# Transposing softmax probabilities in 32x32 blocks on VectorE and through DRAM instead of on TensorE

### What does this kernel compute?

```python
def attention(x, w_q, w_kv, w_dense):            # b=4, s=512, GROUPS=4, HPG=4, KVC=128
    q = jnp.einsum('bsh,he->bse', x, w_q).reshape(b, sq, GROUPS, HPG, KVC)
    kv = jnp.einsum('bsh,he->bse', x, w_kv)
    k, v = jnp.split(kv, 2, axis=-1)             # each reshaped to (b, sk, GROUPS, KVC)
    scores = jnp.einsum('bqgpd,bkgd->bgqpk', q, k) * SCALE
    scores = jnp.where(causal[None, None, :, None, :], scores, -jnp.inf)
    probs = jax.nn.softmax(scores, axis=-1)
    ctx = jnp.einsum('bgqpk,bkgd->bqgpd', probs, v).reshape(b, sq, HEADS * KVC)
    return jnp.einsum('bse,eh->bsh', ctx, w_dense)

def ffn(x, W_up, W_gate, W_down):                # weights first quantised to -1, 0, 1 times a scale
    up = jnp.einsum('bsd,ed->bse', x, wu)
    gate = jnp.einsum('bsd,ed->bse', x, wg)
    return jnp.einsum('bse,de->bsd', jax.nn.silu(up) * gate, wd)

x = _layernorm(x + attention(x, ...))
x = _layernorm(x + ffn(x, ...))
```

### What does the change do?

VectorE transposes the divided probabilities itself, in 32x32 blocks, into a buffer (`turned`). The SP queue writes this to a scratch in DRAM and reads it back in four transfers, one for each block row of keys, so that keys come to lie on the partitions, with the queries in an order of four interleaved quarters. The read back lands in `pt_lo`; ScalarE copies it as the high part (from SBUF, where it was from PSUM before), and GpSimd subtracts for the low part in place (VectorE before). The values product of head n moves from the turn of head n+1 to that of n+2, and the order of the queries is restored when its result is copied out. Divides and reciprocals are now made tile by tile behind each exponential, and the next query's low half comes after them on VectorE. V and K projections get PSUM banks of their own, and their places and those of the dense product in a head's turn shift. The first loads of x go to the space of the residual, and the feed-forward weights have three buffers in place of four.

```diff
 
-PT_AT = {0: 0, 1: 512, 3: 896, 2: 1024}
-PT_CHUNKS = (((0,), 0, 512), ((1, 3), 512, 512), ((2,), 1024, 256))
+
+
+
+PAIRS = (0, 4, 7, 9)
+PER_A = PW // 4
+
+RUNS = {0: ((0,),), 1: ((0, 1),), 2: ((0, 1), (2,)), 3: ((0, 1), (2, 3))}
+
+HALVES = ((0, 128), (128, PER_A))
+TURNS = 4
 
 RAW = 5
-FRAW = 4
+FRAW = 3
...
-        probs = sb("probs", [P, 2, PW])
+        probs = sb("probs", [P, PW])
+        turned = sb("turned", [P, 2, PW])
         pt_hi = sb("pt_hi", [P, PW], F32R)
-        pt_lo = sb("pt_lo", [P, PW], F32R)
-        mid_hi = sb("mid_hi", [P, 2, HPG, S], F32R)
-        mid_lo = sb("mid_lo", [P, 2, HPG, S], F32R)
+        pt_lo = sb("pt_lo", [P, 2, PW], F32R)
+        mid_hi = sb("mid_hi", [P, 6, S], F32R)
...
+        def mid_place(b, h):
+
+            return (b % 2) * 2 + h if h < 2 else 2 + h
+
+        def mid_of(b, h):
+            return mid_hi[:, mid_place(b, h), :], mid_lo[:, mid_place(b, h), :]
+
...
+        def in_quarters(ap, lo, hi):
+
+            return ap.rearrange("p (a c) -> p a c", a=4)[:, :, lo:hi]
+
+        def by_query(ap):
+
+            return ap.rearrange("p (a i r) -> p i a r", a=4, i=QT)
+
+        def in_fours(ap):
+            return ap.rearrange("p (i a r) -> p i a r", a=4, i=QT)
+
+        aside = nc.dram_tensor("aside", (2, P, PW), F32).ap()
...
+            def turn(head, pairs, par):
+
+                sp.wait_ge(turn_landed[par], 16 * TURNS * (pairs + 1))
+                sp.sem_inc(sp_passed, 1)
+                sp.wait_ge(turn_done, head + 1)
+                sp.dma_start(aside[par], turned[:, par, :]).then_inc(turn_sent[par], 16)
+                sp.wait_ge(ctx_ready, START + head - 1)
+                sp.sem_inc(sp_passed, 1)
+                sp.wait_ge(turn_sent[par], 16 * (pairs + 1))
+                for kb in range(4):
+                    sp.dma_start(
+                        in_quarters(pt_lo[32 * kb:32 * kb + 32, par, :], 0, PER_A).bitcast(F32),
+                        aside[par].rearrange("(a s) (kb c) -> kb s a c", a=4, kb=4)[kb]).then_inc(turn_landed[par], 16)
...
+                for n in range(N):
+                    turn(g * N + n, g * (N // 2) + n // 2, n % 2)
...
+            def pt_low(head, par):
+
+                for half, (lo, hi) in enumerate(HALVES):
+                    pool.wait_ge(pt_hi_done, START + head * 2 + half + 1)
+                    to = in_quarters(pt_lo[:, par, :], lo, hi)
+                    nc.gpsimd.tensor_tensor(to, to.bitcast(F32), in_quarters(pt_hi[:, :], lo, hi).bitcast(F32),
+                                            ALU.subtract).then_inc(pt_split, 1)
...
-            def pt_evacuate(head, chunk):
-
-                _, at, w = PT_CHUNKS[chunk]
-                act.wait_ge(pt_ready, START + head * 3 - 2 + chunk)
-                copy(pt_hi[:, at:at + w], ps[:, PT_BANKS[chunk], 0:w]).then_inc(pt_hi_done, 1)
+            def pt_high(pairs, par):
+
+                act.wait_ge(turn_landed[par], 16 * TURNS * (pairs + 2))
+                for lo, hi in HALVES:
+                    copy(in_quarters(pt_hi[:, :], lo, hi),
+                         in_quarters(pt_lo[:, par, :], lo, hi).bitcast(F32)).then_inc(pt_hi_done, 1)
 
             def ctx_evacuate(head, b, h):
-                act.wait_ge(ctx_ready, START + head)
-                copy(mid_hi[:, b % 2, h, :], ps[:, CTX_BANK, :]).then_inc(ctx_hi, 1)
...
-            def pt_low(head, chunk):
-                _, at, w = PT_CHUNKS[chunk]
-                dve.wait_ge(pt_hi_done, START + head * 3 - 2 + chunk)
-                low(pt_lo[:, at:at + w], ps[:, PT_BANKS[chunk], 0:w], pt_hi[:, at:at + w]).then_inc(pt_split, 1)
...
+            def reciprocal(head, par, i):
+                dve.wait_ge(exp_done, head * 4 + i + 1)
+                nc.vector.reciprocal(rinv[:, par, i:i + 1], rowsum[:, par, i:i + 1]).then_inc(rinv_done, 1)
+
+            def divide(head, par, i):
+                dve.wait_ge(rinv_done, head * 4 + i + 1)
+                t = probs[:, S_SBUF[i]:S_SBUF[i] + P * (i + 1)]
+                nc.vector.tensor_scalar(t, t, rinv[:, par, i:i + 1], None, ALU.mult).then_inc(normed, 1)
+
+            def turn(head, par, i):
+
+                dve.wait_ge(normed, START + head * 4 + i + 1)
+                for js in RUNS[i]:
+                    at = S_SBUF[i] + P * js[0]
+                    place = PAIRS[js[0]] + i - js[0]
+                    step = PAIRS[js[-1]] - js[-1] - PAIRS[js[0]] + js[0]
+                    to = turned[:, par, :].rearrange("p (kb c r) -> p c kb r", kb=4, r=32)
+                    to = to[:, place:place + step + 1:step, :, :] if step else to[:, place:place + 1, :, :]
+                    last = nc.vector.transpose(to, probs[:, at:at + P * len(js)].rearrange(
+                        "p (j kb k) -> p j kb k", kb=4, k=32))
+                return last
+
...
-                        with dve.If(g > 0):
-                            pt_low(g * N + n, 2)
-
-                    tiles = {1: (0, 1), 2: (2, 3)}.get(h)
-                    if tiles:
+                        dve.wait_ge(turn_sent[par], 16 * (g * (N // 2)))
+                    reciprocal(head, par, 0)
+                    reciprocal(head, par, 1)
+                    divide(head, par, 0)
+                    divide(head, par, 1)
+                    reciprocal(head, par, 2)
+                    turn(head, par, 0)
+                    divide(head, par, 2)
+                    turn(head, par, 1)
+                    reciprocal(head, par, 3)
+                    turn(head, par, 2)
+                    divide(head, par, 3)
+                    turn(head, par, 3).then_inc(turn_done, 1)
+
+                    if h in (2, 3):
...
-            def transpose_chunk(par, chunk):
-                js, _, _ = PT_CHUNKS[chunk]
-                at = 0
-                for j in js:
-                    for i in range(j, QT):
-                        last = nc.tensor.transpose(ps[:, PT_BANKS[chunk], at:at + P],
-                                                   probs[:, par, S_SBUF[i] + j * P:S_SBUF[i] + (j + 1) * P], ident[:])
-                        at += P
-                last.then_inc(pt_ready, 1)
-
-            def transposes_ab(heads, par):
-
-                pe.wait_ge(normed, START + heads * 4 + 4)
-                pe.wait_ge(pt_split, START + heads * 3)
-                transpose_chunk(par, 0)
-                transpose_chunk(par, 1)
-
-            def transposes_c(heads, par):
-                pe.wait_ge(pt_split, START + heads * 3 + 1)
-                transpose_chunk(par, 2)
-
-            def pv(heads, batches):
-
-                pe.wait_ge(pt_split, START + heads * 3 + 3)
+                project(K_BANK, wk_hi[:], wk_lo[:], b).then_inc(k_ready, 1)
+
+            def pv(head, par, batches):
+
                 pe.wait_ge(v_split, START + batches)
-                pe.wait_ge(ctx_split, START + heads)
+                pe.wait_ge(ctx_split, START + head)
                 n = 0
-                for j in (0, 1, 3, 2):
-                    w = S - j * P
-                    at = PT_AT[j]
-                    for v, p in ((v_hi, pt_hi), (v_hi, pt_lo), (v_lo, pt_hi)):
-                        last = mm(ps[:, CTX_BANK, j * P:S], v[:, j * P:(j + 1) * P], p[:, at:at + w],
-                                  start=n == 0, stop=n == 3 * QT - 1)
+                for j in range(QT):
+                    if j < 2:
+                        pe.wait_ge(pt_split, START + head * 2 + j + 1)
+                    of = slice(32 * PAIRS[j], 32 * (PAIRS[j] + QT - j))
+                    to = in_quarters(ps[:, CTX_BANK, :], 32 * j, P)
+                    p_hi = in_quarters(pt_hi[:, :], of.start, of.stop)
+                    p_lo = in_quarters(pt_lo[:, par, :], of.start, of.stop)
+                    for v, p in ((v_hi, p_hi), (v_hi, p_lo), (v_lo, p_hi)):
+                        last = mm(to, v[:, j * P:(j + 1) * P], p, start=n == 0, stop=n == 3 * QT - 1)
                         n += 1
                 last.then_inc(ctx_ready, 1)
...
-                    if n:
-                        transposes_ab(g * N + n - 1, (n - 1) % 2)
-                    else:
-                        with pe.If(g > 0):
-                            transposes_ab(g * N + n - 1, (n - 1) % 2)
...
+                    if n >= 2:
+                        pv(g * N + n - 2, n % 2, g * B + (n - 2) // HPG + 1)
+                    else:
+                        with pe.If(g > 0):
+                            pv(g * N + n - 2, n % 2, g * B)
+
+                    if h == 0:
+                        if b == 0:
+                            pe.wait_ge(wv_split, g + 1)
+                        project(V_BANK, wv_hi[:], wv_lo[:], b).then_inc(vt_ready, 1)
+                    if h == 1:
+                        pe.wait_ge(vt_copied, g * B + b + 1)
+                        for t in range(QT):
+                            last = nc.tensor.transpose(ps[:, V_BANK, t * P:(t + 1) * P],
```

(202 more changed lines are left out.)

307 lines of the change are left out of this document (124 added, 183 removed).

### What did one profiled run look like?

The page is one execution under the profiler, slowest core; times in us unless marked ns, Lnnn a source line. Parts: engine busy times, 40 slices in busy tenths (PEclk is TensorE's granted clock), DMA queues, the critical chain, the costliest instruction groups (busy, mean ns, idle before and its releaser), DMA issues.

```text
span 1156.7 us, 18049 instructions
## 1 busy us (share of the span) xinstructions
PE 1120.1 (97%) x5718; PEld 957.3 (83%) x5718; DVE 727.6 (63%) x1745; ACT 461.7 (40%) x1130; POOL 228.9 (20%) x177
## 2 busy tenths in 40 slices
PE   7799999999999999999999999999999999999997
PEld 6688878888887888888888888888888888888886
DVE  5666676675657666657666677777655545445566
ACT  4454444445444445454444545534232222222221
POOL 6820031030004003001201100033124204204001
PEclk9999999999999999999999999999999999999999
DMA  6720001020010102001010000111101102102011
GB/s 201 245 65 20 27 20 46 22 56 22 25 28 10 48 20 64 19 29 28 1 49 19 27 20 10 37 38 37 37 13 61 36 9 63 36 9 63 0 73 73
DMA packets 26257, 49.42 MB, mean 43 GB/s; under 512 B 2608, under 2 KB 2608, under 8 KB 26160
## 3 DMA queue, kind: packets, MB, share of 16 engines
q1 hardware_dynamic: 19248, 35.66, 9.8%
q10 hardware_dynamic: 6912, 12.59, 3.7%
HBM read 44.04 MB, written 4.19 MB: 42 GB/s over the span
## 4 chain that ended last, share of the span: by engine, by line
PE 85%; DVE 6%; issue 4%; ACT 3%; DMA 1%; ACTq 0%; DVEq 0%; POOL 0%; SPq 0%; POOLq 0%
PE ps L982 59%; PE ps L1249 9%; PE ps L1034 9%; PE ps L1008 5%; DVE probs L819 2%; ACT probs L542 2%; DVE pt_lo L627 1%; DVE negmax L785 1%; PE ps L1078 1%; PE ps L1114 1%; DVE probs L780 1%; ACT qt_hi L488 0%; ACT mid_hi L484 0%; PE ps L1215 0%; DMA raw<-in_w_q 0%
## 5 line engine op out<-in xcount | busy, mean ns | idle before, releaser
L982 PE MATMUL ps<-xt_hi,wa_hi 128*128 128x512 f32 x512 | 202.9, 396 | 0.5 <-DVE wa_lo L627 0.5
L982 PE MATMUL ps<-xt_hi,wa_lo 128*128 128x512 f32 x512 | 199.4, 390 | 0.0
L982 PE MATMUL ps<-xt_lo,wa_hi 128*128 128x512 f32 x512 | 199.4, 389 | 0.0
L542 ACT ACTIVATE probs<-probs,negmax 128x128 f32<-128x128 f32 (+3 forms) x256 | 140.9, 552 | 93.2 <-DVE negmax L785 93.2
L480 ACT CAST pt_hi<-ps 128x512 fp32r<-128x512 f32 (+1 forms) x192 | 93.4, 524 | 115.3 <-PE ps L1008 110.5
L627 DVE TENSOR_TENSOR qt_lo<-ps,qt_hi 128x512 fp32r<-128x512 f32 x64 | 44.2, 691 | 148.4 <-ACT qt_hi L488 148.3
L436 POOL TENSOR_SCALAR raw<-fraw,nthr 128x512 f32<-128x512 f32 x48 | 89.6, 1873 | 215.1 <-DVE wa_hi L702 118.5
L627 DVE TENSOR_TENSOR pt_lo<-ps,pt_hi 128x512 fp32r<-128x512 f32 (+1 forms) x192 | 109.3, 596 | 13.0 <-ACT pt_hi L480 12.9
L1008 PE MATMUL ps<-ident,probs 128*128 128x128 f32 x640 | 92.8, 276 | 25.3 <-DVE probs L819 20.0
L982 PEld LDWEIGHTS ps<-xt_hi,wa_lo 128*128 128x128 f32 x512 | 96.1, 188 | 20.3
L982 PEld LDWEIGHTS ps<-xt_hi,wa_hi 128*128 128x128 f32 x512 | 96.1, 188 | 19.6 <-DVE wa_lo L627 0.9
(11 more groups left out here) (116 smaller groups left out, 2034.3 us busy)
## 6 DMA issues: line engine op xcount, KB each, us to landing
raw<-in_x_t SPq DMA_DIRECT2D x16, 256.0 KB, 2.9
raw<-in_w_q SPq DMA_DIRECT2D x16, 256.0 KB, 2.6
fraw<-in_w_up ACTq DMA_DIRECT2D x16, 256.0 KB, 2.7
fraw<-in_w_gate ACTq DMA_DIRECT2D x16, 256.0 KB, 2.6
resid<-in_x SPq DMA_DIRECT2D x4, 1024.0 KB, 10.9
raw<-in_w_dense SPq DMA_DIRECT2D x16, 256.0 KB, 3.7
fraw<-in_w_down ACTq DMA_DIRECT2D x16, 256.0 KB, 2.6
fraw<-in_w_up SPq DMA_DIRECT2D x16, 256.0 KB, 2.6
```

Of the source, the lines that this page charges most:

```text
L542: nc.scalar.activation(t, t, ACT.Exp, bias=negmax[:, n % 2, i:i + 1], scale=SCALE, accum_out=rowsum[:, n % 2, i:i + 1]).then_inc(exp_done, 1)
L982: last = mm(bank_ap, w, v, start=n == 0, stop=n == len(terms) - 1)
```

### How long did it take before?

| | before |
|---|---|
| device time, median of 3 | 1160.9 us |
| span of the profiled execution | 1156.7 us |
| TensorE matmuls, busy | 1120.1 us (97%) |
| VectorE, busy | 727.6 us (63%) |
| ScalarE, busy | 461.7 us (40%) |
| GpSimd, busy | 228.9 us (20%) |
| chain that ended last, share of TensorE | 85% |
| transposes of the probabilities (L1008), count and idle before them | 640, 25.3 us |

### Faster or slower?

New time over old: 0.9723, so faster.

The changed kernel takes 1129.4 us (median of four runs, 1127.3 to 1132.2) against 1161.1 us before: a ratio of 0.9723, 95% interval 0.9703 to 0.9743. That is 31.7 us less where 71 were forecast, and just above the range of 1068 to 1125 us. The profiled execution took 1126.6 us, at a mean granted clock of TensorE of 0.978 (before 1156.7 us and 0.995).

The account below looks back on a forecast made before the run. TensorE was taken to set the pace of attention. From 1161 us, 63 us for transposes and 6 us for waits and start loads gave 1092 us, less a few where waits close: 1090 us predicted, range 1068 to 1125 us.

Parts of the forecast that it names:

- the sum: Whole kernel: 1161 - 63 - 6 = 1092 us, less a few where waits close.
- TensorE sets the pace, and its ten transposes a head are on the path: Attention stage: TensorE busy 194 of 200 us; removing ten transposes saves about 1.0 us a head, 63 us over 64 heads.
- 6 us for the waits that go and for the start: Attention: TensorE's short waits for divided probabilities mostly go; with the different loads at the start, 6 us saved.
- The round trip through DRAM is off the path: Each head: 640 KB out in 4 us, back in 5 to 6; back near 19 us, wanted after about 25 us.
- The transposes on VectorE: Each head: VectorE's transposes of 1280 columns take 1.3 to 1.7 us, estimated from divides of the same columns (1.27 us).
- Close, not over: Each head: VectorE's chain before the next query's low half takes about 9 us of a 10.9 us head.
- The prediction's way to the other side: Heads: VectorE's transposes at half rate and late read back set 12.5 us a head, about 1195 us; chance of slower 0.11.

### Why was the prediction wrong in its size?

The direction held: 1129.4 us against 1161.1 us before, because TensorE no longer makes ten transposes a head; with ten put back in each head the kernel took 1172.7 us. The size did not hold; 1090 us were forecast, and no term of the sum was for the end of the attention loop. When head 55 of the 64 (counted from 0) starts, the changed kernel is 66.2 us ahead of the one before; at the first down product of the feed-forward block it is 33.1 us ahead, and 6.4 us of that loss are only work that now stands later. The main cause is that the change lengthened VectorE's and the SP queue's chains, which the middle of the loop has room for and the last eight heads and the way into the feed-forward block have not. With VectorE's work in the last group put in another order, and one weight block asked for ahead of the last head's write and read back, both with the same work, the changed kernel went from 1129.4 to 1108.4 us.

- **TensorE sets the pace, and its ten transposes a head are on the path: right for the loop.** Ten transposes were put at 1.0 us a head, 63 us in all. With ten transposes of constants put back, the heads of the middle became 0.98 us longer on average. Not all 64 heads pay for them, as TensorE waits for VectorE anyway in the first six and the last eight: the whole kernel became 43.2 us longer.
- **6 us for the waits that go and for the start: too small for the loop.** Sixteen heads (31 to 47) took 194.2 us before and 173.8 us after; 20.3 us are 1.27 us a head. TensorE's idle time in such a group fell from 5.3 to 2.4 us. So the lead of 66.2 us at head 55 was already close to the 69 us that these two terms give for the whole kernel.
- **The round trip through DRAM is off the path: right for the loop.** 640 KB landed in 3.0 us (forecast 4); the four pieces of the read are issued over 1.75 us and land in 3.2 us each, about 5 us together (forecast 5 to 6); and ScalarE waited 8.7 us in all for them, over 64 heads. GpSimd's subtractions of 1280 columns took 3.1 to 3.2 us, as estimated.
- **The transposes on VectorE: too low, with no harm in a plain head.** 1.3 to 1.7 us were estimated; one head's six took 2.1 us. The turns were still done 7.6 us into a plain head, not 9.
- **"Close, not over" for VectorE's chain: the step that failed.** It was worked out for a plain head and taken for all. In the last group VectorE also does statistics, normalising, the low halves of the feed-forward input and the first ternary weights. These stand behind the turns, and the next query's low half behind them. From the start of head 55 to that of head 63 the changed kernel took 106.5 us, against 96.4 us before; the same heads of the group ahead of it, 39 to 47, took 85.9 us. TensorE waited 11.5 us there for the input's low half and 4.8 us for the query's. Changing only VectorE's order there brought this stretch to 96.1 us and the kernel to 1112.6 us. The prediction's way to the other side, a head of 12.5 us set by VectorE's chain and the transfers, had the right engine but not the place or the reason: these eight heads took 13.3 us each, and TensorE's waits there were for the low halves that stand behind the turns and the preparation, none for the read back.
- **What was not looked at: the loads behind the turns.** This is the second step that failed: the sum has a gain for the loads at the start, and for those at the end it has nothing, without a reason. The diff makes the SP queue issue each head's round trip in order, and cuts the feed-forward weight buffers from four to three, so the fourth block was asked for at 735.35 us, behind the last read back. GpSimd then waited 14.5 us for it, VectorE 9.9 us, and TensorE 7.3 us. With that one load moved ahead the kernel took 1119.9 us, 9.5 us less; on top of the new order of VectorE it gave 4.2 us.
- **The clock.** After the 7.3 us without work TensorE's 128x512 products started 0.43 us apart in place of 0.23 us, until 746.2 us: the lower of its two levels, 1.2 GHz. The same came after the 4.1 us wait that ended at 760.99 us, until 766.7 us. The granted clock was 0.84 and 0.83 in the stretches 740 to 760 and 760 to 780 us. The first cost 1.3 us (a values product took 3.24 us to the next product, 1.96 us at 731.19), the second 2.8 us (16 products in 6.45 us, 3.63 us at 0.227 us each). In the last eight heads it came twice, behind a wait of 2.78 us that ended at 650.28 us (the scores took 3.1 us in place of 1.8) and one of 3.51 us that ended at 688.43 us (a values product took 3.43 us in place of 1.96), with a granted clock of 0.91 in the stretches 640 to 660 and 680 to 700 us, but not behind one of 3.18 us that ended at 703.23 us. So some of the waits cost more than their own length, about 7 us in all.
- **The rest.** The span from the first down product to the end is 339.8 us against 336.8 us; 1.7 us of TensorE's waits there are for the down weights. What made the other part was not tried.

GpSimd's subtraction for head 62 started at 740.90 us, right behind the comparison that waited for the weight block, though ScalarE had copied both halves of its input between 733.83 and 735.2 us. The Trainium skill says in "PSUM — Partial Sum Buffer" (Engine vs sequencer instructions) that the queues of ScalarE, VectorE and GpSimd are strictly first in, first out. The trace agrees. The Trainium skill says in "TensorE: Matmul & The Clock Gate" (Part 1) that the low clock is the default state and that activity lifts it, with 512-column products 426.7 ns apart at the low level. The 0.43 us after the idle stretch agree.

### What carries over to other kernels?

When work moves off the engine that sets the pace, go through the schedule stage by stage and add the moved work to each stage's own load on the other engines. A chain that fits in a plain iteration, here with up to 3 us to spare, can be too long in the iterations that also prepare the next phase. Look as well at every in-order queue that gets a new wait, a DMA queue too: whatever stands behind that wait, like a weight load for the next phase, now comes at its time. Reordering alone can get much of such a loss back: here 21 us of some 30, the 36 us of lead that were gone by the end less the 6 us that only stand later.

### What did the runs show of the hardware?

- VectorE's transposes in 32x32 blocks of float32 took 290 ns for 128x128 and 427 ns for 128x256 (means of 128 and 256), and the divides of tiles of these shapes 272 and 414 ns (means of 64 each): the transposing, and its output in runs of 32, cost little over a plain pass.
- The divides themselves became shorter, from a mean of 488 to 420 ns for the same shapes (559 to 470 ns at 512 columns). Why wasn't tried.
- Moving 84 MB more (133.3 in place of 49.4 MB) in pieces of 5120 and 1280 bytes took the DMA engines from a tenth to half of the time in the middle of the loop (0.10 to 0.52). No wait of TensorE there is put down to them: from head 31 to head 47 it was idle for 2.4 of 173.8 us, against 5.3 of 194.2 us before.
